# Cross-attention, expert-gated attention and feed-forward on one core: the output phase run as one row of 128 steps, entered from the last tile

## What was changed

Both halves become one row of 128 steps in TensorE's program; the spreads of the second half's first steps are issued in the last steps of the first half. The first four spreads are issued right behind the last tile's transposes, with waits on single banks; the PSUM banks of the phase are dealt out anew, and the ring begins with the two buffers that are not `gy`. The residual is taken from `src_all` by TensorE itself (the first half's inside the last tile, the second's at step 34), without VectorE's copy. In the last tile VectorE adds the experts of head pairs 2 and 7 in one reduction each, GpSimd those of the other six. The last tile's sum, reciprocal and gates move from the front of the phase into steps 3, 14, 15, 18 and 22; its values move from steps 0 and 1 to 3 and 4. `wo_low` works in two parts, three of which stand in the last tile. VectorE's take of the first half's result, its `tail_bias` and `tail_end` are split and placed at steps of the row.

```diff
-        p_res, p_bc, p_gm, p_main = sem("p_res"), sem("p_bc", STEPS), sem("p_gm", STEPS), sem("p_main", STEPS)
+        p_bc, p_gm, p_main = sem("p_bc", STEPS), sem("p_gm", STEPS), sem("p_main", STEPS)
-        TAIL_SHIFT = 31
+        TAIL_SHIFT = 27
         AHEAD = 4
+        MID = (DIRECT + E + 1) // 2
+        PE_AT = (3, 4, 8, 27, 34)
+        DVE_AT = (3, 14, 18, 22)
+        ACT_AT = (6, 16, 20, 30)
+        ROUND_AT = (9, 16, 26, 34)
+        LOW_AT = (5, 8, 10, 12, 24, 26, 28, 31, 36, 38, 42, 44)
+        BIAS_AT = (50, 52)
...
-        g_ring = [gy[:, k, :, :].rearrange("p e n -> p (e n)") for k in range(4)]
-        g_ring += [x_att[:, 8 * k:8 * k + 8, :].rearrange("p h s -> p (h s)") for k in range(RING - 4)]
+        g_ring = [x_att[:, 8 * k:8 * k + 8, :].rearrange("p h s -> p (h s)") for k in range(RING - 4)]
+        g_ring += [gy[:, k, :, :].rearrange("p e n -> p (e n)") for k in range(4)]
-        acc = [(ps[:, 0, :], ps[:, 5, :]), (ps[:, 3, :], ps[:, 4, :])]
-        BC = [ps[:, 1, :], ps[:, 6, :], ps[:, 7, :], ps[:, 2, :]]
+        acc = [(ps[:, 6, :], ps[:, 7, :]), (ps[:, 3, :], ps[:, 4, :])]
+        BC = [ps[:, 2, :], ps[:, 0, :], ps[:, 1, :], ps[:, 5, :]]
...
+            def residual(hf):
+                if hf == 0:
+                    pe.wait_ge(xs_x2.sem, xs_x2.at(TILES - 1))
+                for t in range(HT):
+                    pe.matmul(acc[hf][0][:, P * t:P * t + P], src_all[:, HT * hf + t, :], ident, start=(t == 0),
+                              stop=False, skip_group_check=True)
...
                 f_value(i, 15)
+                if i == TILES - 1:
+                    residual(0)
                 f_ptrans(i)
...
             def spread_two(hf, s):
+                if hf == 1 and s < 4:
+                    pe.wait_ge(p_gm.sem, p_gm.at(0, STEPS + s - 2))
...
+                    if hf == 0 and k in (1, 2):
+                        pe.wait_ge(f_vg.sem, f_vg.at(TILES - 1, H - 2 + k))
+                    if hf == 0 and k == 3:
+                        pe.wait_ge(f_att.sem, f_att.at(TILES - 1))
...
+            def experts(beside):
+                for t in range(2 * STEPS + LATE):
+                    ahead, s, late = t + AHEAD, t % STEPS, t - LATE
+                    if t % 2 == 0 and ahead < 2 * STEPS:
+                        if ahead == STEPS:
+                            pe.wait_ge(f_otev.sem, f_otev.at(last))
+                            pe.wait_ge(f_got.sem, f_got.at(last))
+                        spread_two(ahead // STEPS, ahead % STEPS)
+                    if t < 2 * STEPS:
...
+                        main(t // STEPS, s)
+                    if late >= 0 and not direct(late % STEPS):
+                        low(late // STEPS, late % STEPS)
+                    if t < 2 * STEPS:
+                        beside(t // STEPS, s)
...
-            d_sums(last)
-            pe.wait_ge(f_att.sem, f_att.at(last))
-            pe.wait_ge(f_rcs.sem, f_rcs.at(last))
-            experts(0, first_half)
+            spread_two(0, 0)
+            spread_two(0, 2)
+            experts(lambda hf, s: second_half(s) if hf else first_half(s))
             pe.wait_ge(loads["ff"].sem, 16 * FF_LOADS)
-            pe.wait_ge(f_otev.sem, f_otev.at(last))
-            pe.wait_ge(f_got.sem, f_got.at(last))
-            experts(1, lambda s: early_tails(s, (
-                (0, 1), (1, 7), (2, 14), (3, 16), (6, 17), (4, 18), (7, 19), (5, 20), (8, 21), (9, 22), (10, 25)), tail))
...
+            # VectorE, f_gate_value
+                if i == TILES - 1 and h % 2 == 1 and h // 2 in SUM_ON_DVE:
+                    dve.wait_ge(f_vg.sem, f_vg.at(i, h + 1))
+                    dve.tensor_reduce(v[:, h - 1:h + 1, 0:HD],
+                                      gy[:, h % 4 - 1:h % 4 + 1, :, :].rearrange("p k e n -> p k n e"), AX_X,
+                                      ALU.add).then_inc(f_esd.sem, 1)
...
+            def wo_low(k, part):
+                own = slice(DIRECT, MID) if part == 0 else slice(MID, E)
...
-            def tail_end(n):
+            def tail_end(n, t):
...
+            def second_half(s):
+                if s == 5:
+                    tail_take(0)
+                if s == 7:
+                    tail_take(1)
+                early_tails(s, ((0, 11), (1, 14), (2, 28), (3, 31), (4, 32), (5, 34), (6, 36)), tail)
...
-            d_sum(TILES - 1)
-            for k in range(2):
-                wo_low(k)
-            dve.wait_ge(fs_src.sem, fs_src.at(TILES - 1))
-            dve.wait_ge(xs_keep.sem, xs_keep.at(TILES - 1))
-            dve.tensor_copy(z2_t, src_all[:, 0:HT, :]).then_inc(p_res.sem, 1)
-            d_divide(TILES - 1)
-            dve.wait_ge(f_es.sem, f_es.at(TILES - 1))
             experts(0, first_half)
-            dve.tensor_copy(z2_t, src_all[:, HT:2 * HT, :]).then_inc(p_res.sem, 1)
-            tail_take(0)
-            tail_take(1)
-            tail_bias()
-            experts(1, lambda s: early_tails(s, ((0, 5), (1, 9), (2, 25), (3, 29), (4, 30), (5, 31)), tail))
+            experts(1, second_half)
             tail_take(2)
             tail_take(3)
-            late_tails(6, tail)
+            late_tails(7, tail)
```

More of the change, by code:

```diff
@@ L302, in sum_bank, with last_sum_bank @@
             return ps[:, 2 + a, 0:HP]
+        def last_sum_bank(a):
+            return ps[:, 3 + a, 0:HP]
         def oT_banks(i):
@@ L342, in build @@
         f_y, f_vg, f_es = sem("f_y", H), sem("f_vg", H), sem("f_es", 3 * H // 2)
+        f_esd = sem("f_esd")
+        SUM_ON_DVE = (2, 7)
+        ON_POOL = [pair for pair in range(HP) if pair not in SUM_ON_DVE]
         STEPS = HP * E
@@ L398, in build @@
                    for w in (wo_hi, wo_lo)]
-        g_ring = [gy[:, k, :, :].rearrange("p e n -> p (e n)") for k in range(4)]
-        g_ring += [x_att[:, 8 * k:8 * k + 8, :].rearrange("p h s -> p (h s)") for k in range(RING - 4)]
+        g_ring = [x_att[:, 8 * k:8 * k + 8, :].rearrange("p h s -> p (h s)") for k in range(RING - 4)]
+        g_ring += [gy[:, k, :, :].rearrange("p e n -> p (e n)") for k in range(4)]
         wo_now = big_w[:, :, :].rearrange("p (a b) n -> p a (b n)", b=2).rearrange("p a (e n) -> p a e n", e=E)
         LAST_SPLIT = max(s for s in range(STEPS) if not direct(s))
-        acc = [(ps[:, 0, :], ps[:, 5, :]), (ps[:, 3, :], ps[:, 4, :])]
-        BC = [ps[:, 1, :], ps[:, 6, :], ps[:, 7, :], ps[:, 2, :]]
+        acc = [(ps[:, 6, :], ps[:, 7, :]), (ps[:, 3, :], ps[:, 4, :])]
+        BC = [ps[:, 2, :], ps[:, 0, :], ps[:, 1, :], ps[:, 5, :]]
         def tail_banks(n):
-            a, h0, h1 = (1, 6, 7) if n == QUARTERS - 1 else (0, 5, 2) if n == QUARTERS - 2 else (0, 5, 5)
+            a, h0, h1 = (0, 1, 5) if n == QUARTERS - 1 else (6, 7, 2) if n == QUARTERS - 2 else (6, 7, 7)
             return ps[:, a, 0:QTOK], [ps[:, h0, 0:QTOK], ps[:, h1, 0:QTOK]]
@@ L627, in d_values @@
                     pe.wait_ge(f_att.sem, f_att.at(i))
-                    pe.wait_ge(f_es.sem, f_es.at(i))
+                    if i == TILES - 1:
+                        pe.wait_ge(f_es.sem, f_es.at(i, 3 * len(ON_POOL)))
+                        pe.wait_ge(f_esd.sem, len(SUM_ON_DVE))
+                    else:
+                        pe.wait_ge(f_es.sem, f_es.at(i))
                     if not (isinstance(i, int) and i == TILES - 1):
@@ L647, in d_sums @@
                 pe.wait_ge(f_add.sem, f_add.at(i))
+                if i == TILES - 1:
+                    pe.wait_ge(f_otev.sem, f_otev.at(i))
                 if not (isinstance(i, int) and i == TILES - 1):
@@ L653, in d_sums @@
                     for b in range(2):
-                        mm = pe.matmul(sum_bank(a)[SEQ * b:SEQ * b + SEQ, :], ident[own, own], by_batch[own, b, :],
+                        bank = last_sum_bank(a) if i == TILES - 1 else sum_bank(a)
+                        mm = pe.matmul(bank[SEQ * b:SEQ * b + SEQ, :], ident[own, own], by_batch[own, b, :],
                                        start=True, stop=True)
@@ L768, in main @@
                     pe.wait_ge(p_gm.sem, p_gm.at(hf, s + 1))
-                    by_head(hf, wo_now[:, hp, e, :], g_ring[s % RING], s == 0).then_inc(p_main.sem, 1)
+                    by_head(hf, wo_now[:, hp, e, :], g_ring[(STEPS * hf + s) % RING], s == 0).then_inc(p_main.sem, 1)
                 else:
@@ L783, in low @@
                         last_pass=(s == LAST_SPLIT)).then_inc(p_low.sem, 1)
[L785 to L803, removed]
+            def experts(beside):
[7 more added lines that the diff above has]
+                    if t < 2 * STEPS:
+                        if t < 2 * E and s in (0, 1, 4):
+                            pe.wait_ge(wo_split.sem, {0: 2, 1: 3, 4: 4}[s])
+                        elif t < STEPS and s % (2 * E) == 0:
+                            pe.wait_ge(wo_split.sem, 4 * (s // (2 * E)) + 4)
+                        main(t // STEPS, s)
[3 more added lines that the diff above has]
+                        beside(t // STEPS, s)
```

(116 more changed lines are left out.)

## The program it belongs to

```python
# B=16, S=64 (1024 tokens = 8 tiles of 128), D=128, H=16 heads, P=64, E=8 experts, F=512
x = x + xattn(layernorm(x), ctx, mask)            # first layer
src = layernorm(x)
def moe_attn(src):
    q, k = rope(src @ Wq), rope(src @ Wk)         # per head
    gv = gate(src, Wsel_v)                        # top 2 of 8 sigmoids
    v  = einsum('bsd,bhse,hedp->bhsp', src, gv, Wv)
    att = softmax(q @ k.T / sqrt(P))
    o  = att @ v
    go = gate(src, Wsel_o)
    return einsum('bhsp,bhse,hepd->bsd', o, go, Wo)
r1 = layernorm_1(src + moe_attn(src))
r2 = layernorm_2(r1 + relu(r1 @ W1 + b1) @ W2 + b2)
out = x + r2                                      # all in float32
```

## Baseline

| what | value |
| --- | --- |
| median of 3 runs | 457.46 us (456.28 to 457.69) |
| profiled execution, its own time | 456.96 us |
| its span in the trace | 455.2 us |
| TensorE busy | 402.5 us (88%) |
| VectorE busy | 346.8 us (76%) |
| ScalarE busy | 215.6 us (47%) |
| GpSimd busy | 323.2 us (71%) |
| granted TensorE clock, mean | 0.975 of full speed |

### Its profile

How to read it: one execution, slowest core, us unless ns; L and a number is a source line. 1 busy time by engine, 2 the same in 40 slices (tenths; PEclk the granted TensorE clock), 3 DMA queues, 4 the chain that set the end, 5 groups by cost and what they waited for, 6 DMA issues and landing times.

```text
span 455.2 us, 9398 instructions
## 1 busy us (share of the span) xinstructions
PE 402.5 (88%) x3624; PEld 279.4 (61%) x3624; DVE 346.8 (76%) x654; ACT 215.6 (47%) x550; POOL 323.2 (71%) x383
## 2 busy tenths in 40 slices
PE   0883799999999999999998998499989799999965
PEld 0673368778787787886876676265545454554533
DVE  2534879888998898889989976759997784784743
ACT  1276345648466566474565435335534244253321
POOL 4134467878688788787888989559979495796721
PEclk9999979999999999999999999789999999999989
DMA  8900000000000000000020046100000000000000
GB/s 297 370 2 1 1 1 1 1 1 1 2 2 1 1 1 2 3 1 1 3 93 1 1 135 183 55 1 3 0 1 0 1 3 0 6 7 2 1 12 23
DMA packets 5308, 13.94 MB, mean 31 GB/s; under 512 B 784, under 2 KB 1936, under 8 KB 5264
## 3 DMA queue, kind: packets, MB, share of 16 engines
q1 hardware_dynamic: 5264, 13.35, 8.6%
HBM read 12.83 MB, written 0.52 MB: 29 GB/s over the span
## 4 chain that ended last, share of the span: by engine, by line
PE 64%; POOL 13%; DVE 10%; issue 7%; ACT 5%; DMA 1%; DVEq 0%; SPq 0%; POOLq 0%; ACTq 0%
PE ps L759 13%; PE ps L567 6%; PE ps L568 5%; PE ps L569 5%; POOL g_lo L1629 5%; PE ps L550 5%; PE ps L485 4%; PE ps L638 3%; POOL gy L1563 3%; PE ps L599 3%; PE ps L519 3%; PE ps L575 3%; PE ps L751 2%; PE ps L831 2%; PE ps L507 2%
## 5 line engine op out<-in xcount | busy, mean ns | idle before, releaser
L1260 DVE TENSOR_TENSOR gy<-ps,gate 128x512 f32<-128x512 f32 x128 | 84.8, 684 | 15.1 <-PE ps L569 7.9
L1563 POOL TENSOR_TENSOR gy<-gy 128x512 f32<-128x512 f32 x64 | 84.6, 1322 | 11.2 <-DVE gy L1260 11.2
L1629 POOL TENSOR_TENSOR g_lo<-gy,g_hi 128x512 fp32r<-128x512 f32 x52 | 69.0, 1349 | 22.8 <-ACT g_hi L1097 21.9
L1488 DVE TENSOR_TENSOR gy<-ps,oT_all 128x512 f32<-128x512 f32 x88 | 56.4, 681 | 22.0 <-PE ps L751 21.6
L567 PE MATMUL ps<-wv_hi,srcT_hi 128*128 128x512 f32 x128 | 59.5, 465 | 4.3 <-DVE gy L1260 3.3
L1097 ACT ACTIVATE g_hi<-gy 128x512 fp32r<-128x512 f32 x52 | 32.4, 630 | 51.3 <-DVE gy L1488 44.5
L1565 POOL TENSOR_TENSOR gy<-gy 128x256 f32<-128x256 f32 x64 | 49.1, 767 | 5.0
L568 PE MATMUL ps<-wv_lo,srcT_hi 128*128 128x512 f32 x128 | 51.5, 402 | 0.0
L569 PE MATMUL ps<-wv_hi,srcT_lo 128*128 128x512 f32 x128 | 51.4, 402 | 0.0
L759 PE MATMUL ps<-g_lo,wo_hi 64*128 64x512 f32 x160 | 49.7, 621 | 0.0
L1629 POOL TENSOR_TENSOR g_lo<-x_att,g_hi 128x512 fp32r<-128x512 f32 x28 | 36.2, 1301 | 12.4 <-ACT g_hi L1097 12.1
(11 more groups left out here) (205 smaller groups left out, 854.7 us busy)
## 6 DMA issues: line engine op xcount, KB each, us to landing
oT_all<-in_Wv SPq DMA_DIRECT2D x8, 512.0 KB, 11.1
big_w<-in_Wo SPq DMA_DIRECT2D x8, 512.0 KB, 3.7
x_all<-in_x SPq DMA_DIRECT2D x1, 512.0 KB, 3.5
c_all<-in_ctx SPq DMA_DIRECT2D x1, 512.0 KB, 4.5
gy<-in_mask SPq DMA_DIRECT2D x1, 512.0 KB, 5.9
Wq_sb<-in_Wq SPq DMA_DIRECT2D x1, 512.0 KB, 6.9
Wk_sb<-in_Wk SPq DMA_DIRECT2D x1, 512.0 KB, 7.7
late_w<-in_const_sel SPq DMA_DIRECT2D x1, 512.0 KB, 3.5
```

Of the source, the lines that this page charges most:

```text
L1260: dve.tensor_tensor(gy[:, h % 4], Y[h % 2].rearrange("p (e n) -> p e n", e=E), gate[:, i % 2, 0, h, :].unsqueeze(2).broadcast_to([P, E, HD ...
L1488: dve.tensor_tensor(g_ring[s % RING], BC[s % 4], oT_all[:, 2 * quad + pair, hf * HTOK:(hf + 1) * HTOK], ALU.mult).then_inc(p_gm.sem, 1)
L1563: pool.tensor_tensor(g[:, :, 0:4, :], g[:, :, 0:4, :], g[:, :, 4:8, :], ALU.add).then_inc(f_es.sem, 1)
L1629: pool.tensor_tensor(g_lo[:, q % 4, :], g_ring[s % RING], g_hi[:, q % 4, :].bitcast(F32), ALU.subtract).then_inc(p_lo.sem, 1)
```

## Forecast, written ahead of the run

TensorE, nearly full inside the output phase, was taken as the bound, with gains only at the seams: 7.5 + 2.5 + 2.0 + 0.8 = 12.8 us, from 457.46 to 444.7 us, between 440 and 451.

## Measured

New time over old: 0.9718, so faster.

The changed kernel takes 444.23 us (median of 4 executions, 443.18 to 445.49) against 457.38 us for the kernel before (also a median of 4, one execution more than in the table above): a ratio of 0.9718, 95% interval 0.9686 to 0.9750, or 13.1 us less. The profiled execution spans 441.4 us, 13.8 us less than the 455.2 us before.

What follows compares the result with a forecast made beforehand.

Steps and rivals of the forecast that it cites:

- The entry: Between VectorE's last gating and the first product with Wo: product at about 287.5 instead of 294.5, 7.5 of 9.5 us saved.
- The middle: Between the output phase's two halves: 4.5 us with TensorE busy 1.9, of which 2.5 us goes.
- The end of the second half: 2.16 us of final adds before the last multiplication; one of two moved behind it, 2.0 us saved with the wait around them.
- Relief of GpSimd in the last tile: In the last tile, taking two head pairs off GpSimd saves perhaps 0.8 us.
- a step itself gets no cheaper: Output phase, 302 to 334 us: TensorE busy 30.60 of 32 us, so gains lie only at the seams; no saving counted.
- The rival that did not come: First half: VectorE sets the pace, 64 steps take 0.2 us more each, about 458 us; chance of slower 0.04.

## Afterwards

### Why the prediction was right

The forecast was 444.7 us and the measurement 444.23. The mechanism was right as a whole: TensorE's idle time at the seams, and the clock, were what could be won. The terms were not all right, and the closeness of the total is partly luck.

**The main cause.** TensorE is the engine that the output phase waits for, and the change takes away the places where it stood and the low clock that followed. Read from the two profiled executions, these are 6.55 us at the entry, 2.3 of clock behind it, 4.8 of standing in the first half and the middle, and 1.4 in the second half; the last tile and the tail give 2.3 back. The other 1.1 of the spans' 13.8 us are scatter ahead of any changed work (0.7) and a remainder that is not assigned (0.4). With the old entry, the old seam in the middle and undivided low parts put back into the changed kernel, it took 456.76 us, against 456.94 for the kernel before on the same chip (ratio 1.0012, 0.9994 to 1.0029). The entry alone put back cost 7.1 us; a seam alone cost 5.7, but one dearer than the old seam (below). In the trace of the changed kernel TensorE is busy 56.00 of 56.00 us in the first half and 64.20 of 64.20 in the second.

**The entry, forecast at 7.5 us.** The first product was to come at 287.5 us of the span and came at 288.1; the stretch from the last tile's transposes to it shrank from 9.69 to 3.14 us, 6.55 saved. Behind it the clock gave another 2.3 us: the first steps ran at a granted clock of 0.66 before, at 1.00 after. The two together are 8.9, less the 0.8 us by which the last tile grew. That the clock falls where TensorE stands was tried by filling the old entry's waits with products that nothing reads: the clock went from 0.63 in the entry and 0.73 behind it to 1.00 in both, and the same 76 matmuls took 3.80 instead of 5.10 us. On the whole kernel the filling gained 0.9 us, within the noise, because the extra products themselves ran 1.8 us too long. The loss behind the entry is not the same in every execution: in one with the old entry, of the kernel with all three parts put back, the clock behind it was 1.00, and in one with the changed entry and the low parts of Wo taken whole it was at the lower level after 1.40 us of standing. So the 2.3 us hold for the execution that was profiled. The Trainium skill, in "TensorE: Matmul & The Clock Gate", section "Part 1: The HAM clock gate", says that the engine's clock is set to 1.2 or 2.4 GHz by how busy it has lately been; these runs agree (0.52 of full speed after 3.72 us of standing, 1.00 with the waits filled), but for the execution that fell after 1.40 us of standing they show no reason.

**The middle, forecast at 2.5 us.** Of the 4.57 us there, 2.0 were work that stays, so 2.6 went. The step held. With the seam put back, but without the residual's products in it, the kernel took 5.7 us more, as TensorE then stood 3.72 us unbroken and ran the next 3.0 us at 0.52 of the clock. So the agreement of the three parts' total with the kernel before is partly made of a middle that was some 3 us dearer than the old one, in place of parts that were not put back.

**The end of the second half, forecast at 2.0 us.** This term was too high, and its reading was at fault. The chain of waits went through 2.16 us of final adds on VectorE, but TensorE had products to run beside most of them and stood only 0.33 us behind them. Another 0.98 us of standing, which the forecast did not name, lay behind quarter 0's final adds in the middle of the second half. Both are gone in the changed kernel, where the adds are split: the stretch from the second half's first product to VectorE's take of its result shrank by 1.37 us, and TensorE's idle time in it from 1.35 to 0.04. This is read from the traces alone; no run isolated it.

**Relief of GpSimd in the last tile, forecast at 0.8 us.** This step failed. The last tile became 0.82 us longer; it now holds the first half's residual (1.05 us on TensorE) and three low parts. With all eight sums back on GpSimd the last tile was 0.5 us longer still, but the first product came 1.2 us sooner after it, and the whole kernel took 443.13 us, ratio 0.9729 against 0.9718, no difference. The reductions take 1.92 and 2.01 us of VectorE, one of them ahead of the first multiplication, which takes back what they give in the last tile.

**What the sum left out.** The first half before had 2.2 us in which TensorE idled, most of it behind one low part of Wo that held VectorE for 3.91 us; the forecast took that stretch as full ("a step itself gets no cheaper") and gave the idle time no term. It is gone, but not by the halving: with whole low parts in the changed kernel the time was the same (0.9733), and no part took over 1.33 us; what removed it was not isolated. On the other side the profiled tail took 1.45 us more, in good part at a lower clock (0.81); with the same tail code other runs showed sixteen of its matmuls at 4.84 to 6.03 us, and the one trace of the kernel before at 4.83. So it varies with the same code; whether the change has a part in it stays open. The 12.8 us forecast and 13.1 measured agree because what was too high (the end of the second half, and the relief of GpSimd) or left out as a loss (the tail) is made up by what was left out as a gain (the idle time of the first half).

**The rival that did not come.** VectorE was to set the pace of the first half with its new work. It is busy 50.67 of 56 us there and TensorE 56.00, so it does not.

### What to carry to other kernels

Where one engine is nearly full inside a phase, look for the seams: let the engines begin the next phase's first steps before the old phase ends, and put short side work (sums, gates, copies) into the steps, where the other engines have room. Count a wait of TensorE together with the matmuls behind it that run at the lower clock; a seam without work in it can cost more than its idle time (here 5.7 us for 3.72 of standing). The length of a step in the chain of waits is not what its removal saves: ask how long the full engine stood behind it (here 0.33 us of 2.16). A reduction that moves from a busy engine onto the path of the next phase's first step has to be weighed against that step: here no gain was measured.

### What the runs showed of the hardware

A subtraction of two SBUF operands on VectorE (128x640) took 0.81 us at best and 3.91 us once, in the kernel before, while GpSimd worked through three subtractions without a pause. The two engines in the timeline:

```profile
329.06 1.30 POOL L1629 TENSOR_TENSOR g_lo<-x_att,g_hi 128x512 fp32r<-128x512 f32 x1
...
329.63 3.91 DVE L1395 TENSOR_TENSOR wo_lo<-big_w,wo_hi 128x640 fp32r<-128x640 f32 x1
...
330.31 2.55 POOL L1629 TENSOR_TENSOR g_lo<-gy,g_hi 128x512 fp32r<-128x512 f32 x2
```

GpSimd's third ends at 332.86 us and VectorE's at 333.54, 0.7 us later, about the time of an undisturbed one: here it looks as if VectorE had waited for all three. The Trainium skill, in "SBUF — State Buffer", section "SBUF: two separate sides", says that a VectorE operation with two SBUF inputs and a GpSimd operation that reads SBUF exclude each other for the whole instruction. The trace agrees, and goes beyond one instruction. But it does not always go so: with the old entry put back, a VectorE subtraction (128x384) ended within 1.36 us beside three GpSimd ones in a row, before the second of these can have ended:

```profile
296.15 4.10 POOL L1702 TENSOR_TENSOR g_lo<-gy,g_hi 128x512 fp32r<-128x512 f32 x3
...
296.49 1.36 DVE L1322 TENSOR_TENSOR wo_lo<-big_w,wo_hi 128x384 fp32r<-128x384 f32 x1
```

What decides between the two was not tried; that the 3.91 us are such a wait stays argued.

A reduction of 1,024 elements per partition with a stride of 64 elements between the terms took 1.92 and 2.01 us, one over neighbouring elements 1.21 us. The first kind leaves 128 results per partition and the second 16. Whether the stride is the cause was not tried.
